# Expert stage: full-width transpositions side by side, one bank for the down projection, first gates turned earlier

**Profiler page.** How to read it: one execution, slowest core, us unless ns; L and a number is a source line. 1 busy time by engine, 2 the same in 40 slices (tenths; PEclk the granted TensorE clock), 3 DMA queues, 4 the chain that set the end, 5 groups by cost and what they waited for, 6 DMA issues and landing times. The chain is left out here.

```text
span 1398.0 us, 37231 instructions
## 1 busy us (share of the span) xinstructions
PE 1180.3 (84%) x14447; PEld 933.7 (67%) x14447; DVE 903.6 (65%) x1659; ACT 880.6 (63%) x1516; POOL 551.8 (39%) x612
## 2 busy tenths in 40 slices
PE   0041779977499999999999999999599999999998
PEld 0041754455277777777777777788368888888886
DVE  1358658944566777777666666765476767677662
ACT  2010027711277777777777777777478888888886
POOL 6778017941102222222111222211265565656553
PEclk9955789988699999999999999999799999999999
DMA  4631220011000000000000000000223242322322
GB/s 57 125 66 20 64 87 1 0 60 52 1 2 2 3 0 0 0 0 0 0 0 0 0 0 0 0 2 2 49 67 91 61 102 59 88 67 68 92 61 61
DMA packets 72371, 49.26 MB, mean 35 GB/s; under 512 B 38381, under 2 KB 70419, under 8 KB 72275
## 3 DMA queue, kind: packets, MB, share of 16 engines
q1 hardware_dynamic: 69103, 45.04, 13.3%
q0 software_dynamic: 3200, 3.28, 1.4%
HBM read 44.46 MB, written 3.84 MB: 35 GB/s over the span
## 5 line engine op out<-in xcount | busy, mean ns | idle before, releaser
L1521 ACT ACTIVATE m_G<-m_PH,B1S,SC 128x400 f32<-128x400 f32 x512 | 308.8, 685 | 44.0 <-PE m_PH L787 43.6
L1073 ACT ACTIVATE a_AT<-a_PS,SC 100x800 f32<-100x800 f32 x256 | 237.3, 927 | 49.3 <-PE a_PS L1120 45.0
L1567 PE MATMUL m_PY<-m_G,W2S 128*64 128x400 f32 x1024 | 211.0, 501 | 3.7 <-DVE m_YW L1419 3.4
L901 DVE TENSOR_TENSOR a_TS<-a_PTT,a_TS 64x400 f16<-64x400 f32 x256 | 146.4, 572 | 87.0 <-ACT a_TS L1052 83.0
L1120 PE MATMUL a_PS<-a_TS,a_H 128*64 128x200 f16 (+1 forms) x2048 | 200.0, 250 | 0.0
L1120 PE MATMUL a_PS<-a_TS,a_L 128*64 128x200 f16 (+1 forms) x2048 | 199.9, 250 | 0.0
L1208 PE MATMUL a_PO<-a_AT,a_U 100*64 100x200 f32 x2048 | 196.3, 332 | 0.0
L787 PE MATMUL m_PH<-m_H,W1S 128*64 128x400 f16 x1024 | 191.6, 335 | 0.5 <-ACT m_G L1521 0.3
L787 PE MATMUL m_PH<-m_L,W1S 128*64 128x400 f16 x1024 | 191.3, 334 | 0.0
L1052 ACT CAST a_TS<-a_PTT 64x400 f16<-64x400 f32 x256 | 123.9, 484 | 65.1 <-PE a_PTT L1120 61.9
L1487 POOL TENSOR_TENSOR m_ACC<-m_ACC,m_YW 128x400 f32<-128x400 f32 x112 | 116.0, 1036 | 120.5 <-DVE m_YW L1419 120.5
(11 more groups left out here) (222 smaller groups left out, 2214.4 us busy)
## 6 DMA issues: line engine op xcount, KB each, us to landing
m_WBS<-turn_dram SPq DMA_DIRECT2D x128, 200.0 KB, 3.9
T<-kernels_dram SPq DMA_DIRECT2D x32, 312.5 KB
out_dram<-m_OUT SPq DMA_DIRECT2D x16, 200.0 KB
Z<-in_L_tok_item_emb_dram,IDX POOLq DMA_INDIRECT x100, 3.3
W1N<-in_L_ffn_W_dram SPq DMA_DIRECT2D x2, 512.0 KB
POS<-in_L_tok_pos_emb_dram SPq DMA_DIRECT2D x2, 350.0 KB
W1R<-in_L_ffn_W_dram SPq DMA_DIRECT2D x1, 512.0 KB
W2S<-in_L_ffn_W_dram SPq DMA_DIRECT2D x1, 512.0 KB
```

Source lines behind the costliest of these rows:

```text
L901: nc.vector.tensor_tensor(ts[other, h % 2, :], PTT[own, 0:NC], ts[own, h % 2, :], ALU.subtract).then_inc(sem("a_tlow"), 1)
L1073: nc.scalar.activation(AT[k][:], PS[k % 2][0:S, :, 0:NC], ACT.Tanh, scale=SC[0:S, 0:1]).then_inc(sem("a_tanh"), 1)
L1521: nc.scalar.activation(G[e % 2][:, k, c, :], PH[i][:, 0:NC], ACT.Gelu, bias=B1S[:, e, c:c + 1], scale=SC[:, 2:3]).then_inc(sem("m_gelu"), 1)
L1567: last = nc.tensor.matmul(PY[e % 2][k * HID:(k + 1) * HID, 0:NC], W2S[:, e, c, :], G[e % 2][:, k, c, :], start=(c == 0), stop=(c == 1))
```

**Timings so far.**

- time, median of 3 runs: 1400.82 us (1400.72 to 1401.02)
- profiled execution: time, span: 1399.84 us, 1398.0 us
- mean granted TensorE clock: 0.944
- busy over the span: PE, DVE, ACT, POOL: 84%, 65%, 63%, 39%
- busy PE from 1100 to 1300 us, granted clock: 100%, 1.00
- busy DVE, ACT, POOL from 1100 to 1200 us: 70%, 83%, 59%
- down projection (L1567), busy: 211.0 us
- up projection (L787, m_PH), busy: 191.6 us (high part), 191.3 us (low part)

**Task.**

```python
logits = xt @ Wr + br
top_p, top_idx = jax.lax.top_k(softmax(logits), 2)
weights = top_p / top_p.sum(axis=-1, keepdims=True)
xn = (xt - mu) * rsqrt(var + LN_EPS)
xe = xn[None] * ln_g[:, None] + ln_b[:, None]
h = gelu(einsum('end,edh->enh', xe, W1) + b1)      # 64 -> 256
y = einsum('enh,ehd->end', h, W2) + b2             # 256 -> 64
out = (weights[:, :, None] * y at top_idx).sum(axis=1)
h = h + out
```

**Patch.** Both transpositions use one matmul of full width in place of two halves. The transposed sums get a bank of their own (`PO`), and the transposition of the next group's tiles and that of the last group's sums now stand next to each other behind the first down projection of a group. The down projection has one bank (`PY`) in place of two and waits for the weighing just before. The first group's gates are turned into `PO`'s bank, ahead of the first down projection. The other engines' orders are shifted: mostly one expert later, the scaling to the start of the next group, the last group's output one expert earlier.

```diff
-                if not isinstance(g, int) or g >= 3:
-                    pe.wait_ge(sem("m_out"), g - 2)
                 for t in range(GT):
-                    last = column_halves(PT[t // 4][:, (t % 4) * S:(t % 4 + 1) * S],
-                                         EXN[b][:, t, :, :].rearrange("s d h -> s (d h)"), EYE[0:S, 0:S], P,
-                                         start=True, stop=True)
+                    last = nc.tensor.matmul(PT[t // 4][:, (t % 4) * S:(t % 4 + 1) * S],
+                                            EXN[b][:, t, :, :].rearrange("s d h -> s (d h)"), EYE[0:S, 0:S],
+                                            start=True, stop=True)
...
-            PY = [pb(st, f"m_PY{i}", [P, 512]) for i in range(2)]
+            PY = pb(st, "m_PY", [P, 512])
+            PO = pb(st, "m_PO", [P, 512])
+            PWT0 = PO[0:EXPERTS * GT, NC:NC + S]
...
                     route(0, 0, 2)
+                    gates_out(0)
                     squares(1, 1)
                     scale(1, 1)
...
-                        if e == 3 and exists(g - 1):
+                        if e == 2 and exists(g - 1):
                             finish(g - 1, nb)
                         if exists(nxt):
-                            if e == 1:
+                            if e == 2:
                                 low(nxt, nb)
-                            if e == 1 and first(g):
-                                gates_out(0)
-                        if exists(g + 2):
-                            if e == 6:
-                                squares(g + 2, b)
-                            if e == 7:
-                                scale(g + 2, b)
+                        if exists(g + 2) and e == 7:
+                            squares(g + 2, b)
+                        if exists(nxt) and e == 0 and not first(g):
+                            scale(nxt, nb)
                         if e > 0:
                             weigh(n - 1, e - 1, g)
                         elif exists(g - 1):
                             weigh(n - 1, EXPERTS - 1, g - 1)
-                        if exists(g + 2) and e == 4:
+                        if exists(g + 2) and e == 5:
                             centre(g + 2, b)
-                        if exists(nxt) and e in (1, 2, 3):
-                            route(nxt, nb, e - 1)
-                        if exists(nxt) and e == 5:
+                        if exists(nxt) and e in (2, 3, 4):
+                            route(nxt, nb, e - 2)
+                        if exists(nxt) and e == 6:
                             gates_out(nxt)
...
                 def down(n, e):
-                    if late(n):
-                        pe.wait_ge(sem("m_yw"), n - 1)
+                    if not first(n):
+                        pe.wait_ge(sem("m_yw"), n)
...
-                            last = nc.tensor.matmul(PY[e % 2][k * HID:(k + 1) * HID, 0:NC], W2S[:, e, c, :],
+                            last = nc.tensor.matmul(PY[k * HID:(k + 1) * HID, 0:NC], W2S[:, e, c, :],
...
                 def transpose_out(g, b):
                     pe.wait_ge(sem("m_acc"), EXPERTS * (g + 1))
+                    if not first(g):
+                        pe.wait_ge(sem("m_out"), g)
                     for p in range(GT // 2):
-                        last = column_halves(PT[0][:, p * P:(p + 1) * P], ACC[b][:, p * S:(p + 1) * S], EYE[:], S,
-                                             start=True, stop=True)
+                        last = nc.tensor.matmul(PO[0:S, p * P:(p + 1) * P], ACC[b][:, p * S:(p + 1) * S], EYE[:],
+                                                start=True, stop=True)
...
                         for i in range(4):
                             up(n, e, b, i)
+                        if e == 1 and first(g):
+                            turn_gates(0)
                         if e > 0:
                             down(n - 1, e - 1)
                         elif exists(g - 1):
                             down(n - 1, EXPERTS - 1)
-                        if e == 2 and exists(g - 1):
-                            if exists(nxt):
-                                pe.wait_ge(sem("m_l2"), 2 * nxt + 2)
-                            transpose_out(g - 1, nb)
+                        if e == 1 and exists(nxt):
+                            transpose_in(nxt, nb)
+                        if e == 1 and exists(g - 1):
+                            transpose_out(g - 1, nb)
                         if exists(nxt):
-                            if e == 0:
-                                transpose_in(nxt, nb)
-                            if e == 1:
+                            if e == 2:
                                 logits(nxt, nb)
-                            if e == 1 and first(g):
-                                turn_gates(0)
-                            if e == 5:
+                            if e == 6:
                                 turn_gates(nxt)
```

More of the change, by code:

```diff
@@ L1410, in gates_out @@
                         dve.wait_ge(sem("m_gates_stored"), g * 16)
-                    nc.vector.tensor_copy(WT[:], PWT).then_inc(sem("m_wt"), 1)
+                    nc.vector.tensor_copy(WT[:], PWT0 if first(g) else PWT).then_inc(sem("m_wt"), 1)
                 def weigh(n, e, g):
@@ L1418, in weigh @@
                         dve.wait_ge(sem("m_acc"), n - 1)
-                    nc.vector.scalar_tensor_tensor(YW[e % 2][:], PY[e % 2][:, 0:NC], B2S[:, e:e + 1], WBS[:, e, :],
+                    nc.vector.scalar_tensor_tensor(YW[e % 2][:], PY[:, 0:NC], B2S[:, e:e + 1], WBS[:, e, :],
                                                    ALU.add, ALU.mult).then_inc(sem("m_yw"), 1)
@@ L1430, in finish @@
                                             X[0:S, ds(g * GT, GT), :].rearrange("s (k p) d -> s p k d", k=2),
-                                            PT[0][0:S, :].rearrange("s (p k d) -> s p k d", p=GT // 2, k=2),
+                                            PO[0:S, :].rearrange("s (p k d) -> s p k d", p=GT // 2, k=2),
                                             ALU.add).then_inc(sem("m_out"), 1)
@@ L1497, in main @@
                         if exists(nxt):
-                            if e == 0:
+                            if e == 1:
                                 logit_scale(nxt, nb)
-                        if exists(g + 2) and e == 6:
+                        if exists(g + 2) and e == 7:
                             rstd(g + 2, b)
@@ L1505, in main @@
                             accumulate(n - 1, EXPERTS - 1, nb)
-                        if exists(nxt) and e == 2:
+                        if exists(nxt) and e == 3:
                             exponent(nxt, nb)
@@ L1529, in main @@
                         gelu(g * EXPERTS + e, e)
-                        if exists(g + 1) and e == 0:
+                        if exists(g + 1) and e == 1:
                             high(g + 1, 1 - b)
-                        if exists(g + 2) and e == 5:
+                        if exists(g + 2) and e == 6:
                             square(g + 2, b)
@@ L1550, in turn_gates @@
                     pe.wait_ge(sem("m_wg"), g + 1)
-                    nc.tensor.matmul(PWT, WG[:], EYE[0:S, 0:S], start=True, stop=True).then_inc(sem("m_wt_ps"), 1)
+                    nc.tensor.matmul(PWT0 if first(g) else PWT, WG[:], EYE[0:S, 0:S], start=True, stop=True).then_inc(sem("m_wt_ps"), 1)
                 def up(n, e, b, i):
```

**Estimate beforehand.** TensorE was taken as the expert stage's limit, stopping where VectorE weighs late. Routing 13, scaling 6 and transpositions 4 less 6 us gained made 17 us slower: 1418 us, 8 in 10 between 1406 and 1428.

**Effect.** Change in run time: +2.0%.

The kernel got slower: 1429.03 us (median of 4 runs, 1426.69 to 1430.21) against 1400.77 us, ratio 1.0196 with a 95% interval of 1.0184 to 1.0208. The profiled execution's span is 1428.4 us, 30.4 us longer. Of that, 25.0 us lie in the expert stage, counted from its first logits matmul to the end: 1398.0 - 980.04 = 418.0 us before, 1428.4 - 985.48 = 442.9 us after.

What follows compares the result with a forecast made beforehand.

Steps and rivals of the forecast that it cites:

- the larger part: Expert stage, one bank: a down waits until VectorE has weighed the product before; 13 us at routing, 6 us at scaling.
- The wait behind the routing: Next group's routing on VectorE: the weighing behind its last part ends late, stalling TensorE about 0.9 us in 15 groups, 13 us.
- The wait behind the scaling: Scaling now stands before the last weighing: TensorE stalls 0.4 us in 14 groups, 6 us.
- The transpositions: Full width in place of two halves: nothing back, 0 to 0.5 us per group lost to less hidden weight loads, 4 us.
- The first group: Gates turned earlier: TensorE's waits of 3.17 and 1.87 us, and some smaller ones, mostly go, about 6 us gained.

**Why the prediction was wrong.**

Forecast were 1418 us and a range of 1406 to 1428; measured were 1429.0. The direction was right, and so was the mechanism of the larger part, TensorE waiting for VectorE. The price of the full-width transpositions was far too small, the wait behind the routing was too small, and two further terms were off in opposite directions.

The slowdown has two causes of nearly equal size. The first is the single bank of the down projection. TensorE may start a down only when VectorE has weighed the one before, and VectorE is held by the routing of the next group and by the scaling. With two banks put back and nothing else, the kernel took 1412.5 us, 16.6 us less, and the two gaps of each group, 1.13 and 0.43 us, were gone. The kernel of before with one bank and nothing else took 1411.9 us, 11 us more. The second is the full width of the transpositions: with halves put back and nothing else, the kernel took 1414.0 us, 15.1 us less. With both put back it took 1399.8 us, as before the change.

- **The wait behind the routing** was forecast at 0.9 us in 15 groups, 13 us. It was 1.13 us, 17 us. The argument held: the routing and the weighing behind it take 10.1 us, and the next down could start 9.4 us after the logits. What was left out are the 0.13 us from the weighing's end to the down's first matmul and about 0.1 us ahead of the routing.
- **The wait behind the scaling** was forecast at 0.4 us in 14 groups, and is 0.43 us in the median, 5.8 us in all. Right.
- **The transpositions** are the step that failed most. The forecast took one of full width to cost nearly what two halves do: nothing back, 0 to 0.5 us lost per group, 4 us. With halves put back alone the kernel took 15.1 us less. In the stage it is 0.71 us in each group and 1.8 us in the first one, 11.9 us together. The forecast named a weight load (the step that brings a matmul's weights into TensorE) that is less hidden behind 100 columns. The traces don't contradict that, but no run separates it from other causes. A wide load is recorded with 201 ns on the mean and a half one with 140, and the wide matmuls followed each other every 1.87 us / 16 = 117 ns where a pair of halves took 1.38 / 16 = 86 ns. The Trainium skill ("TensorE: Matmul & The Clock Gate", LDWEIGHTS) puts a load at its columns divided by 1.2, in ns: as an estimate 107 ns for 128 columns and 53 for 64. The recorded loads are longer than both, and the measurement counts; the wide pitch of 117 ns lies near the estimate, and the pair's 86 ns lie below two half loads one after the other. The down ahead of the transposition lasted 1.49 us before wide and 1.38 us before half matmuls. The Trainium skill ("TensorEngine Tiling (Array Packing)", Key Properties) says that a change of the tiling mode drains the engine; the 0.11 us agree with that.
- **The first group** was forecast to give back 6 us, chiefly the waits of 3.17 and 1.87 us for the first gates. From its first logits to the second group's first down it became 7.0 us shorter, 5.5 us without a transposition that only moved. That this is near 6 is luck: it is the net of a larger gain and of 1.1, 0.4 and 1.8 us for the routing, the scaling and the wide transposition in this group, which the forecast counted elsewhere. The gain itself is about 8.8 us. Some 3 us of it were not named: the tiles' transposition now stands behind the first down, and in place of TensorE's wait of 9.49 us for VectorE's normalised tiles there are one of 3.54 us for ScalarE's gelu and one of 2.95 us for the tiles.
- **Not forecast: time ahead of the stage.** The medians are 28.3 us apart and the expert stages 25.0, so some 3.3 us lie ahead of the stage. In the two profiles it is 5.4 us, since these are of unlike executions. Of 21 executions of the kernel before, seven had a mean granted clock of 0.943 or 0.944 and took 1399.1 us in the median, fourteen had 0.971 to 0.974 and took 1401.2 us. The profile of before is of the first kind (0.944), that of after of the second (0.973). From 76 to 150 us the granted clock was 0.50 in the three profiles of the first kind among the eight kernels run, and the token mixing's first matmul began at 158.5 to 159.8 us; in the five of the second kind it was 1.00, and the matmul began at 160.8 to 162.2 us. All eight kernels had executions of both kinds, so the difference goes with the execution and not with the kernel. It makes about 2 of the 5.4 us. Why the lower clock goes with the shorter time stays open. About 0.6 us are the first group's transposition, which is done wide at the end of the attention part (1.96 us from its first matmul to the next product, against 1.37). The rest, some 2.7 us of the 28.3, stays open. The kernel of before with one bank, whose instructions up to the expert stage are those of before, shows such a rest too: 2.6 of its 11.2 us are not in its stage.

In the stage the sum is: in the 14 middle groups the downs stand 31.2 us further apart (16.7 at the routing, 5.4 at the scaling, 10.0 at the transpositions, less 0.9 elsewhere), the first group is 7.0 us shorter, of which 1.5 only moved, and the end 0.8 us longer: 25.0 us.

One cost didn't show in the slowdown at all. The new order lets ScalarE wait 1.0 us in each group for centred tiles, and gelu then runs late: 9 us, but only with two banks, where twelve gelus follow without a pause. With one bank ScalarE waits as long, but TensorE has just stood still for 1.13 us, and ScalarE pauses again after four gelus. With two banks and the centring moved ahead of the routing's third part the gap was gone and the kernel took 1405.4 us in place of 1412.5; with one bank the same move made it 4.7 us slower. That is in the main why two banks gave 16.6 us back and not the 23 of the two gaps, and why the new order, with two banks and halves, came out at 1399.8 us, no better than before. Two banks, halves and the earlier centring together were not run. As an estimate, the stage would take 421.4 us with two banks and the earlier centring, less the 427.4 - 416.0 = 11.4 us that halves saved with two banks: 410 us, against 418 before.

**What to carry to other kernels.**

With one buffer between a saturated engine and its consumer, the slack is the producer's other work between two uses, here 1.35 us for a weighing of 0.63 us. What counts is the longest stretch between two weighings, and not the busy share (64% here): the 2.2 us of the routing's second part were absorbed, while the 3.3 us of its third part and the 2.7 us ahead of and in the scaling, waits for GpSimd included, each made a gap. Find the gaps from start to start of a repeated instruction, and check a releaser that the trace names against the program: here it named an engine on which the instruction didn't depend. Gaps are not to be added up as gains, since taking one away can uncover the next.

**What the runs showed that I had not expected.**

A transposition in two 64-column halves is faster than one of full width for 100 columns of float32: 1.38 against 1.87 us for 8 tiles at a granted clock of 1.00, with twice the instructions. For 128 columns with a weights' side of 100 the two forms are close, 0.88 against 0.97 us. In the first group the tiles' transposition took 3.73 us wide at a granted clock of 0.50 and 2.40 us in halves at 0.65; as the clocks differ, the loss at one low clock isn't shown.

Of one and the same kernel, the executions with the lower mean granted clock (0.944 in place of 0.973) were about 2 us shorter.
